# Local attention: two head groups of logits issued together, and the global chain spread over the slots of a tile

**Profile.** One profiled execution on the slowest core, in us unless ns is written; L12 is line 12 of the kernel. 1 busy time (PEld: TensorE's weight loads), 2 busy tenths in 40 slices (PEclk: granted clock), 3 DMA queues, 4 the chain that ended last, 5 costly groups with the idle time before them and its releaser, 6 DMA issues. The chain is left out here.

```text
span 1948.2 us, 47149 instructions
## 1 busy us (share of the span) xinstructions
PE 1795.8 (92%) x15172; PEld 1373.1 (70%) x15173; DVE 1581.4 (81%) x3678; ACT 1311.2 (67%) x3629; POOL 417.5 (21%) x671
## 2 busy tenths in 40 slices
PE   5879999999679999999999999999999999979997
PEld 2447777777657777777777777777777777767775
DVE  6885777777888999999999999999999999944445
ACT  1115888888357878878878878778778788733442
POOL 2131222221321121121121221211211211101552
PEclk9996999999679999999999999999999999989999
DMA  2006000000221211211211211211112112131224
GB/s 61 1 26 79 1 0 0 0 0 0 87 55 31 49 34 27 51 30 27 51 30 27 51 30 27 51 30 37 41 30 47 34 27 49 24 93 31 73 67 146
DMA packets 74742, 75.76 MB, mean 39 GB/s; under 512 B 15289, under 2 KB 67138, under 8 KB 70466
## 3 DMA queue, kind: packets, MB, share of 16 engines
q1 hardware_dynamic: 70338, 66.07, 15.1%
q0 software_dynamic: 4352, 9.05, 1.3%
HBM read 22.25 MB, written 18.25 MB: 21 GB/s over the span
## 5 line engine op out<-in xcount | busy, mean ns | idle before, releaser
L1288 DVE TENSOR_REDUCE smin<-psum 128x1 f32<-128x1024 f32 (+7 forms) x512 | 384.1, 750 | 28.4 <-PE psum L1157 24.1
L1370 ACT ACTIVATE prob_long<-psum,smin 128x1024 f32<-128x1024 f32 (+3 forms) x256 | 244.2, 954 | 178.5 <-DVE smin L1288 175.4
L1155 PE MATMUL psum<-ks,qs 128*128 128x512 f32 (+3 forms) x768 | 296.6, 386 | 13.0 <-ACT prob_long L1370 11.4
L1156 PE MATMUL psum<-ksw,qs 128*128 128x512 f32 (+3 forms) x768 | 257.7, 348 | 0.0
L659 ACT ACTIVATE prob<-psum,smin 128x128 f32<-128x128 f32 x512 | 182.7, 385 | 89.9 <-DVE smin L608 89.9
L1166 PE MATMUL psum<-ident,prob_long 128*128 128x128 f32 x1664 | 228.7, 276 | 1.2 <-ACT probT_long L1379 1.2
L806 POOL CAST ws<-wkh 128x128 fp32r<-128x128 f32 x33 | 9.7, 294 | 871.6 <-PE psum L1105 871.5
L1180 PE MATMUL psum<-probT_long,v 128*64 128x256 f32 (+1 forms) x1792 | 193.9, 367 | 0.4 <-ACT probT_long L1379 0.2
L1166 PEld LDWEIGHTS psum<-ident,prob_long 128*128 128x128 f32 x1664 | 178.3, 141 | 12.2 <-issue 10.8
L1155 PEld LDWEIGHTS psum<-ks,qs 128*128 128x128 f32 x768 | 145.5, 189 | 53.5 <-ACT prob_long L1370 33.9
L1296 DVE TENSOR_SCALAR prob_long<-prob_long,recip 128x1024 f32<-128x1024 f32 (+3 forms) x256 | 175.6, 686 | 9.0
(11 more groups left out here) (253 smaller groups left out, 4032.7 us busy)
## 6 DMA issues: line engine op xcount, KB each, us to landing
ksw<-ks SPq DMA_DIRECT2D x66, 512.0 KB, 5.4
rows_of_slots<-zero SPq DMA_DIRECT2D x9, 528.0 KB, 8.4
xg<-rows_of_slots SPq DMA_DIRECT2D x18, 264.0 KB, 2.7
rows<-rows_of_tokens SPq DMA_DIRECT2D x64, 64.0 KB, 4.8
yg<-results_of_tokens SPq DMA_DIRECT2D x16, 256.0 KB, 4.2
rows_of_tokens<-xn SPq DMA_DIRECT2D x8, 256.0 KB, 2.3
out_x<-x SPq DMA_DIRECT2D x8, 256.0 KB, 3.0
results_of_tokens<-ys,dest POOLq DMA_INDIRECT x72
```

Source lines behind the costliest of these rows:

```text
L1155: nc.tensor.matmul(bS[j % 2][:, o:e], qs[:, u, h, q], ks[:, u, h, o:e], start=True, stop=False, skip_group_check=True)
L1156: nc.tensor.matmul(bS[j % 2][:, o:e], qs[:, u, h, q], ksw[:, u, h, o:e], start=False, stop=(e < n), skip_group_check=True)
L1288: nc.vector.tensor_reduce(smin[:, j:j + 1], bS[j % 2][:, 0:(qt + 1) * P], AX.X, ALU.min).then_inc(smin_ready, 1)
L1370: nc.scalar.activation(prob[j % 2][:, j % NP // 2, 0:n], bS[j % 2][:, 0:n], ACT.Exp, bias=smin[:, j:j + 1], scale=-1.0, accum_out=sums[:, ...
```

**Old kernel.**

| what | before |
|---|---|
| median of 3 runs (1950.21 to 1953.33) | 1952.36 us |
| profiled execution: own time / span | 1949.94 / 1948.2 us |
| local attention's logits, first and last start | 148.0 to 492.9 us |
| 200 to 480 us: records of logits matmuls, 64 a tile | 1718, so 10.43 us a tile |
| 300 to 350 us: busy PE / DVE / ACT, of 50 us | 48.83 / 38.76 / 42.38 us |
| 300 to 350 us: granted TensorE clock | 1.00 |
| one global normalise, from its reduce (306.74) to the end of its multiply (307.89) | 1.15 us |
| one local values, start to the start of the next (303.18 to 303.62) | 0.44 us |
| one global transposes, likewise (308.84 to 309.06) | 0.22 us |

**Computes.**

```python
def _L0_attn_ref(x, w_qkv, w_out, b_out):       # x: 4 x 1024 x 128, layer-normed
    ...                                          # q, k, v: 16 heads of 8
    logits = einsum('bnqhd,bnkhd->bhnqk', qb, kn) * scale   # blocks of 64 queries, 192 keys
    logits = where(valid, logits, NEG)                      # a window of 64 keys around the query
    out_local = einsum('bhnqk,bnkhd->bnqhd', softmax(logits), vn)
    kg, vg = k[:, ::64], v[:, ::64]                         # 16 global keys of a sequence
    lg = einsum('bnhd,bghd->bhng', q, kg) * scale
    out_global = einsum('bhng,bghd->bnhd', softmax(lg), vg)
    return (out_local + out_global) @ w_out + b_out
```

**Modification.** Each call of the logits now treats two groups: both masks, then their matmuls interleaved, so that neighbouring matmuls take different 32 input rows. It is called in slots 0 and 2 instead of in all four. The four groups have a bank each. To make room, the projection shares the bank of the values, and the global logits share the bank that the window's values and the global transposes already had. The steps of the global chain move to other slots: its logits and shift to slot 0, its exponential to slot 1, its normalise to slot 2, its transposes and eviction to slot 3 of the same tile (before, these two ran in slot 0 of the next one); the window's values move from slot 2 to slot 1.

```diff
--- before.py
+++ after.py
@@ -539,7 +539,8 @@
             nc, ctx, "own vg_done vg_spread vgw_done vgw_out front v_done vp_ready sg_done gs_ready "
             "gexp_done gpn_ready gpT_done gpT_ready s_done smin_ready exp_done recip_ready p_ready pT_done pT_out o_done "
             "oT_ready y_done x_done")
-        bS, bP, bO, bV, bG, bY = core.bank[0:2], core.bank[2:4], core.bank[4], core.bank[5], core.bank[6], core.bank[7]
+        bS, bP, bO, bV = core.bank[0:4], core.bank[4:6], core.bank[6], core.bank[7]
+        bY, bG = bO, bV
         FRONT = 4
         zero = sb("zero", [P, 8, ROW]); spare = sb("spare", [P, BLOCKS, ROW - C], I32)
         (zero_made, slots_zero, slots_spare) = sems(nc, ctx, "zero_made slots_zero slots_spare")
@@ -605,7 +606,7 @@
 
             def smallest(it, u, g):
                 dve.wait_ge(s_done, NG * it + g + 1)
-                nc.vector.tensor_reduce(smin[:, Q4 * g:Q4 * g + Q4], bS[g % 2][:].rearrange("p (h k) -> p h k", h=Q4), AX.X, ALU.min).then_inc(smin_ready, 1)
+                nc.vector.tensor_reduce(smin[:, Q4 * g:Q4 * g + Q4], bS[g][:].rearrange("p (h k) -> p h k", h=Q4), AX.X, ALU.min).then_inc(smin_ready, 1)
 
             def normalise(it, u, g):
                 hs = slice(Q4 * g, Q4 * g + Q4)
@@ -640,14 +641,14 @@
                 old = entered(it, u, g, 1)
                 if live(old[0]):
                     normalise(*old)
-                if g == 1 and live(it):
+                if g == 0 and live(it):
                     global_shift(it)
+                if g == 2 and live(it):
+                    global_normalise(it)
                 if g == 2 and live(it - 2):
                     add(it - 2)
                 if g == 3 and live(it - 2):
                     emit_tile_stats(nc, core.x, m.st, it - 2)
-                if g == 3 and live(it):
-                    global_normalise(it)
             run(dve, slot, chain.start)
 
         @block.scalar
@@ -656,7 +657,7 @@
                 act.wait_ge(smin_ready, NG * it + g + 1)
                 after(act, pT_done, NG * (it - 1) + g + 1)
                 for h in range(Q4 * g, Q4 * g + Q4):
-                    last = nc.scalar.activation(prob[:, h, :], bS[g % 2][:, (h % Q4) * P:(h % Q4 + 1) * P], ACT.Exp,
+                    last = nc.scalar.activation(prob[:, h, :], bS[g][:, (h % Q4) * P:(h % Q4 + 1) * P], ACT.Exp,
                                                 bias=smin[:, h:h + 1], scale=-1.0, accum_out=sums[:, h:h + 1])
                 last.then_inc(exp_done, 1)
 
@@ -689,16 +690,16 @@
             def slot(it, u, g):
                 if g == 0 and live(it - 2):
                     keep_output(it - 2)
-                if g == 3 and live(it):
+                if g == 2 and live(it):
                     keep_values(it, u)
                 if live(it):
                     exps(it, u, g)
                 old = entered(it, u, g, TURN)
                 if live(old[0]):
                     evict(*old)
-                if g == 0 and live(it - 1):
-                    keep_global(it - 1, 1 - u)
-                if g == 2 and live(it):
+                if g == 3 and live(it):
+                    keep_global(it, u)
+                if g == 1 and live(it):
                     global_exp(it)
             run(act, slot, peel=4)
 
@@ -718,13 +719,13 @@
 
             def local_values(it, u):
 
-                after(pe, gpT_ready, it)
+                pe.wait_ge(gs_ready, it + 1)
                 for w in range(2):
                     last = nc.tensor.matmul(bV[:, w * C:(w + 1) * C], xw[:, u, w * W:w * W + P], m.wv[:], start=True, stop=True)
                 last.then_inc(v_done, 1)
 
             def global_logits(it, u):
-                after(pe, gs_ready, it)
+                after(pe, gpT_ready, it)
                 nc.tensor.matmul(bG[:, 0:H0 * G0], qt[:, u, :], kg[:, bass.ds(it // TB, 1)].rearrange("p b h g -> p (b h g)"),
                                  start=True, stop=True).then_inc(sg_done, 1)
 
@@ -735,18 +736,23 @@
                     last = nc.tensor.transpose(bV[:, f * P:(f + 1) * P], gpn[:, f * P:(f + 1) * P], core.ident[:])
                 last.then_inc(gpT_done, 1)
 
-            def logits(it, u, g):
-                if g == 0:
+            def logits(it, u, a):
+
+                if a == 0:
                     pe.wait_ge(front, FRONT * (it + 1))
-                after(pe, exp_done, NG * it + g - 1)
+                after(pe, exp_done, NG * (it - 1) + 2 * a + 2)
                 rows = m.mask[:, bass.ds((it // 2) % (TB // 2) + u, 1), :].broadcast_to([P, Q4, P])
-                nc.tensor.matmul(bS[g % 2][:].rearrange("p (h k) -> p h k", h=Q4), core.identb[:], rows, start=True, stop=False,
-                                 skip_group_check=True)
+                for g in (2 * a, 2 * a + 1):
+                    nc.tensor.matmul(bS[g][:].rearrange("p (h k) -> p h k", h=Q4), core.identb[:], rows, start=True, stop=False,
+                                     skip_group_check=True)
                 for h in range(Q4):
-                    for w in range(2):
-                        last = nc.tensor.matmul(bS[g % 2][w * W:(w + 1) * W, h * P:(h + 1) * P], qe[32 * g:32 * g + 32, u, h, w * W:(w + 1) * W],
-                                                kw[32 * g:32 * g + 32, u, w * W:w * W + P], start=False, stop=True, skip_group_check=True)
-                last.then_inc(s_done, 1)
+                    for g in (2 * a, 2 * a + 1):
+                        part = slice(32 * g, 32 * g + 32)
+                        for w in range(2):
+                            last = nc.tensor.matmul(bS[g][w * W:(w + 1) * W, h * P:(h + 1) * P], qe[part, u, h, w * W:(w + 1) * W],
+                                                    kw[part, u, w * W:w * W + P], start=False, stop=True, skip_group_check=True)
+                        if h == Q4 - 1:
+                            last.then_inc(s_done, 1)
 
             def turn(it, u, g):
                 pe.wait_ge(p_ready, NG * it + g + 1)
@@ -760,7 +766,7 @@
 
                 pe.wait_ge(vp_ready, it + 1)
                 pe.wait_ge(pT_out, NG * (it + 1))
-                after(pe, oT_ready, it)
+                after(pe, x_done, it)
                 for w in range(2):
                     for g in range(NG):
                         for j in range(Q4):
@@ -774,25 +780,24 @@
 
                 pe.wait_ge(gpT_ready, it + 1)
                 pe.wait_ge(oT_ready, it + 1)
-                after(pe, x_done, it)
                 for f in range(2):
                     nc.tensor.matmul(bY[:, 0:C], gpT[:, u, f, :], vgw[:, bass.ds(it // TB, 1), f, :].rearrange("p b c -> p (b c)"),
                                      start=(f == 0), stop=False)
                 nc.tensor.matmul(bY[:, 0:C], oT[:], m.w_outp[:], start=False, stop=True).then_inc(y_done, 1)
 
             def slot(it, u, g):
-                if live(it):
-                    logits(it, u, g)
+                if live(it) and g % 2 == 0:
+                    logits(it, u, g // 2)
+                if g == 3 and live(it):
+                    global_turn(it)
                 old = entered(it, u, g, TURN)
                 if live(old[0]):
                     turn(*old)
-                if g == 0 and live(it - 1):
-                    global_turn(it - 1)
-                if g == 1 and live(it):
+                if g == 0 and live(it):
                     global_logits(it, u)
                 if g == 1 and live(it - 2):
                     project(it - 2, u)
-                if g == 2 and live(it):
+                if g == 1 and live(it):
                     local_values(it, u)
                 if g == 3 and live(it - 1):
                     values(it - 1, 1 - u)
```

**Estimate beforehand.** A loop through VectorE and TensorE was to bound local attention: its terms sum to 10.97 us, said 11.0, 0.55 us a tile longer, times 32, about 18 us slower. Predicted 1970 us, range 1940 to 2008.

**Effect.** The kernel now needs 2.4% more time.

The changed kernel takes 1995.79 us (median of 4 runs, 1993.86 to 2007.98) where the kernel before, beside it, takes 1951.69 us: a ratio of 1.0237, 95% interval 1.0219 to 1.0255. It is slower by 44 us; I had forecast 18.

What follows compares the result with a forecast made beforehand.

Steps and rivals of the forecast that it cites:

- forecast 18: Whole kernel: each tile 0.55 us longer, times 32, about 18 us slower; chance of slower 0.68.
- two groups of logits issued together: TensorE's logits: four matmuls at a time, two groups about 1.6 us instead of 2.65, leaving 8.3 us of work a tile.
- The loop: Chain through VectorE and TensorE, from logits round to the global transposes and values: 10.97 us, said 11.0, a tile.
- forecast 8.7: ScalarE's work in a tile, about 8.7 us, bounding it equally well with VectorE's 8.1 if nothing waited.
- 0.7 + 0.9 + 1.15: Loop terms on VectorE between second logits and global transposes: minimum 0.7, normalise 0.9, global normalise 1.15 us.
- The step that failed: TensorE's operations in the loop of 10.97 us: summed from given durations, with no term for a falling clock.
- row groups that overlap only partly: Joint logits on TensorE: partial overlap of input rows would lengthen the loop twice per tile, the slower direction.

**Why the prediction had the direction right and the size wrong.**

The main cause of the loss is where the change puts the global normalise. TensorE needs its result for the global transposes, and the last transposes, the values and the next tile's logits stand behind those in TensorE's order. TensorE waits 2.29 us for it in every tile from 200 to 480 us. With the global transposes moved behind the values and the add moved ahead of the global normalise, nothing else changed, the kernel took 1936.7 us instead of 1995.79 us, less than the kernel before the change (1951.34 us beside it).

- **TensorE sets the pace before; two groups of logits issued together relieve it.** I forecast 1.6 us for two groups, masks included, instead of 2.65. Measured: 1.56 us (307.50 to 309.06), which leaves TensorE 8.38 us of work in a tile, against the 8.3 forecast. With the joint logits and their four banks, but the global chain left in its old slots, the kernel took 1930.34 us, so this half of the change is no loss; its tiles take 9.96 us instead of 10.43. The Trainium skill, "TensorEngine Tiling (Array Packing)", section "Key Properties", says that different tiles of the array can load weights and multiply in parallel; this trace agrees, with 32 records in 1.03 us where 16 took 1.02.
- **The loop: there, but mis-sized.** I forecast that the new order closes a loop of logits, minima, normalises, transposes and values of 10.97 us (the terms as written give 10.95, and 10.97 with 0.22 us for the global transposes), said 11.0, and so 0.55 us a tile more than the 10.43 before. The loop is what sets the tile: at the full clock it takes 11.25 us, in which TensorE is busy 8.38, VectorE 8.16 and ScalarE 9.00 us (forecast 8.7). From the end of the second logits to the global transposes I had 2.75 us (0.7 + 0.9 + 1.15), and it took 2.94 (313.89 to 316.83): 0.1 us of the difference is the multiply of the global normalise, 528 ns on average instead of 425, the rest hand-offs. In the kernel with eight more matmuls in TensorE's wait, where the clock stays at 1.00, every second tile has an idle 0.43 us of issue on top, which the trace before also had, as 0.38 us, and which I left out. Its tiles take 11.46 us on average, 1.03 more than before and not 0.55: from the first projection to the last (rows below) it takes 344.7 us and the kernel before 314.0, so the loop costs 31 us there.
- **Luck in the number.** That this kernel's time, 1972.0 us, is only some 20 us over the kernel before, close to the forecast 18, is luck. From its first masks to its first projection it takes 24.0 us (155.7 to 179.7) and the kernel before 38.7 (147.7 to 186.4), where the granted clock from 150 to 200 us was 0.63 instead of 0.95. Against that, 8 us more pass in it ahead of the local attention, which the change doesn't touch.
- **The step that failed: the granted clock.** My sum took every TensorE operation at the full clock, as the profile before showed it, for a kernel in which I had myself made TensorE idle for a quarter of the time. In the changed kernel the clock falls to 0.50 from about 317.5 to 321 us, soon after a wait of 2.29 us, and again in about every second tile: such a tile takes 12.70 us instead of 11.25. Eight more matmuls in that wait kept the clock at 1.00 and made the kernel 24 us faster (1995.79 to 1972.0); from the first projection to the last, 19 us of it (364.0 to 344.7). That is more than half of the loss of 44 us, and the sum had nothing for it. The range reached up to 2008 us for another reason, row groups that overlap only partly, which did not come about (1.56 us): that the measured time lies inside the range is luck too.

The two levels, 1.2 and 2.4 GHz, are in the Trainium skill, "TensorE: Matmul & The Clock Gate", Part 1; its section "A second HAM failure mode: psum-queue depth-cycling" tells of a kernel in which short idle times between groups of matmuls make the clock go to and fro. This trace agrees: 1.00, then 0.50, then 1.00 within one tile.

The rows of the projection (durations min/median/max, first and last start) before, in the changed kernel, and with the eight more matmuls:

```profile
L781 PE MATMUL psum<-w_outp,oT x64: 275/275/421, 186.4 to 500.4; 128*128 128x128 f32 x64
```

```profile
L786 PE MATMUL psum<-w_outp,oT x64: 275/275/275, 178.9 to 542.9; 128*128 128x128 f32 x64
```

```profile
L786 PE MATMUL psum<-w_outp,oT x64: 275/275/276, 179.7 to 524.4; 128*128 128x128 f32 x64
```

**What to carry to other kernels.**

When an engine that set the pace gets less work, follow the program orders round one whole tile and back: the longest loop of "waits for" and "stands behind" is the new tile, whatever the busy shares say. Put a step that waits for a long chain of another engine behind the work that needs nothing of it, here the transposes behind the values. And price the idle time that a loop leaves on TensorE twice, once as time and once as a clock that may fall.

**What was not expected.**

Filling a wait with useless matmuls made the kernel 24 us faster. A low clock also lengthens the loop in which the wait stands: with the eight matmuls of one group issued before the eight of the other, the clock of 50 us stretches went down to 0.60 and single tiles took 17 us (265.34 to 282.43 us between two global transposes) instead of 11.65 at 1.00, the wait still being 2.27 us. The kernel before and three of the variants (global transposes behind the values, eight more matmuls in the wait, global chain in its old slots) kept 1.00 from 200 to 450 us, and TensorE has no wait above 1.11 us there; the changed kernel and the one with the groups one after the other lost it, and have the wait of 2.26 to 2.29 us in each tile there. What exactly makes the clock fall was not tried further, and waits are not all there is to it: in the kernel before, the clock stood at 0.50 from 150 to 185 us although TensorE was busy for all of these 35 us, and rose at about 187 us. The full clock of its later tiles, which I took for the whole, did not hold for the first ones.

Two groups issued one after the other from different input rows took 1.51 us together, half a microsecond less than twice the 1.02 us that one group took before. Whether different rows overlap in part even without interleaving, or a fixed part of a call is paid only once, was not tried.

The multiply of the global normalise on VectorE had three durations: 0.42 us with the global transposes behind the values, 0.53 in the changed kernel and 1.07 with the groups one after the other. They go with the time in which it overlapped GpSimd's own multiply (`qe`): 0.06, 0.25 and 0.79 us in the tiles looked at (from 312.60, 305.00 and 230.96 us). That the overlap is the cause was not tried.
